# A two-layer graph network on one core: tables in DRAM by partition, source rows placed by VectorE

## The diff under test

The tables of x, h, x1 and the result are laid out in DRAM as they are in SBUF: all rows of partition 0, then all of partition 1, and so on. x is brought into this order on the host, and the result out of it. A store or load of several windows is then one piece per partition. The row of a node in h and x1 is no longer its number; VectorE works it out from the number, in the payload, one piece of 28 tiles at a time (`place_sources`), and GpSimd waits for that instead of for the payload's load. With `SPAN` = 784 rows a partition, node n is at ((n >> 2) & 127) * 784 + (n >> 9) * 4 + (n & 3).

```diff
+SPAN = STORED * BLOCKS
-        def by_window(t):
-            return t.rearrange("(w p c) f -> p w (c f)", p=P, c=BLOCKS)
+        def by_partition(t):
+            return t.rearrange("(p r) f -> p (r f)", p=P)
         def windows(w0, n):
-            return table[:, w0 * WCOLS:(w0 + n) * WCOLS].rearrange("p (w f) -> p w f", f=WCOLS)
+            return slice(w0 * WCOLS, (w0 + n) * WCOLS)
...
-                sp.dma_start(windows(k * X_WINS, n), by_window(x)[:, k * X_WINS:k * X_WINS + n, :])\
-                    .then_inc(s["x_in"], 16)
+                cols = windows(k * X_WINS, n)
+                sp.dma_start(table[:, cols], x[:, cols]).then_inc(s["x_in"], 16)
...
-                    sp.dma_start(by_window(to)[:, done * QUAD:g * QUAD, :], windows(done * QUAD, (g - done) * QUAD))\
-                        .then_inc(stored, 16)
+                    cols = windows(done * QUAD, (g - done) * QUAD)
+                    sp.dma_start(to[:, cols], table[:, cols]).then_inc(stored, 16)
...
-                    pool.wait_ge(s["payload_in"], 16 * (t // PIECE + 1))
+                    pool.wait_ge(s["sources"], t // PIECE + 1)
...
+            def place_sources(m):
+                node = pay[:, m * PIECE * ROW:(m + 1) * PIECE * ROW].rearrange("p (t f) -> p t f", f=ROW)[:, :, 0:1]
+                g = s["source_step"]
+                dve.wait_ge(s["payload_in"], 16 * (m + 1))
+                wait(dve, s["sources"], m)
+                nc.vector.tensor_scalar(source_p[:, :, :], node, 2, P - 1, ALU.arith_shift_right, ALU.bitwise_and)\
+                    .then_inc(g, 1)
+                nc.vector.tensor_scalar(source_w[:, :, :], node, SHIFT, 2, ALU.arith_shift_right,
+                                        ALU.logical_shift_left).then_inc(g, 1)
+                nc.vector.tensor_scalar(source_c[:, :, :], node, BLOCKS - 1, None, ALU.bitwise_and).then_inc(g, 1)
+                dve.wait_ge(g, 4 * m + 3)
+                nc.vector.scalar_tensor_tensor(out=source_p[:, :, :], in0=source_p[:, :, :], scalar=float(SPAN),
+                                               in1=source_w[:, :, :], op0=ALU.mult, op1=ALU.add).then_inc(g, 1)
+                dve.wait_ge(g, 4 * m + 4)
+                nc.vector.tensor_tensor(node, source_p[:, :, :], source_c[:, :, :], ALU.add).then_inc(s["sources"], 1)
+            place_sources(0)
...
+                if t % PIECE == LOT // 2 and t // PIECE + 1 < PIECES:
+                    place_sources(t // PIECE + 1)
```

More of the change, by code:

```diff
@@ L131, in cg_table @@
     return table.reshape(FEAT, FEAT * SPH)
-W_BLOCKS = [(0, 3), (1, 1), (2, 4), (5, 5)]
 W_BLOCKS = [(0, 3), (1, 1), (2, 4), (5, 5)]
@@ L218, in build @@
         part_i = at("part_i", C + 11872, [P, PIECE], i32)
+        source_p = at("source_p", C + 16704, [P, PIECE, 1], i32)
+        source_w = at("source_w", C + 16832, [P, PIECE, 1], i32)
+        source_c = at("source_c", C + 16960, [P, PIECE, 1], i32)
         dx = [at("dx0", C + 12000, [P, GROWS, FEAT]), dx1]
@@ L268, in build @@
                  "hT_ready", "hT_copied", "y_ready", "y_used", "msg_ready",
-                 "x1_stored", "out_stored", "mix_ready", "consts_step", "numbers", "staged", "related"]
+                 "x1_stored", "out_stored", "mix_ready", "consts_step", "numbers", "staged", "sources", "source_step", "related"]
         s = {n: sem(n) for n in names}
@@ L369, in _ @@
             load_feat(1)
-            store(1, x1, s["x1_stored"])
+            store(1, by_partition(x1), s["x1_stored"])
             sp.wait_ge(s["x1_stored"], 16 * len(STORE_ENDS))
@@ L373, in _ @@
                 wait(sp, dn[2]["centred"], n - 1)
-                sp.dma_start(dx[n % 2][:, :, :].rearrange("p (w c) f -> p w (c f)", c=BLOCKS),
-                             by_window(x1)[:, n * GROUP:(n + 1) * GROUP, :]).then_inc(dx_in[n % 2], 16)
+                sp.dma_start(dx[n % 2][:, :, :].rearrange("p r f -> p (r f)"),
+                             by_partition(x1)[:, windows(n * GROUP, GROUP)]).then_inc(dx_in[n % 2], 16)
                 if n >= 2:
@@ L447, in _ @@
                 act.wait_ge(dn[1]["h"], n + 1)
-                act.dma_start(by_window(h_out)[:, n * GROUP:(n + 1) * GROUP, :],
-                              h_new[:, slot, :, :].rearrange("p (w c) f -> p w (c f)", c=BLOCKS))\
-                    .then_inc(h_stored[slot], 16)
+                act.dma_start(by_partition(h_out)[:, windows(n * GROUP, GROUP)],
+                              h_new[:, slot, :, :].rearrange("p r f -> p (r f)")).then_inc(h_stored[slot], 16)
             def copy_hT(q):
@@ L1112 @@
     arrays = {
-        "x": padded(x, TABLE),
+        "x": padded(x, TABLE).reshape(WINS, P, WCOLS).transpose(1, 0, 2).reshape(P, WINS * WCOLS),
         "dst": dst_slots.reshape(P, TILES),
@@ L1128 @@
     rows_out = nc.dram_tensor("sorted_rows", (SLOTS, ROW), mybir.dt.int32, kind="Internal").ap()
-    h_out = nc.dram_tensor("h", (KEPT, FEAT), mybir.dt.float32, kind="Internal").ap()
-    x1 = nc.dram_tensor("x1", (KEPT, FEAT), mybir.dt.float32, kind="Internal").ap()
-    out = nc.dram_tensor("out", (KEPT, FEAT), mybir.dt.float32, kind="ExternalOutput").ap()
+    h_out = nc.dram_tensor("h", (P * SPAN, FEAT), mybir.dt.float32, kind="Internal").ap()
+    x1 = nc.dram_tensor("x1", (P * SPAN, FEAT), mybir.dt.float32, kind="Internal").ap()
+    out = nc.dram_tensor("out", (P, STORED * WCOLS), mybir.dt.float32, kind="ExternalOutput").ap()
     build(nc, *args, rows_out, h_out, x1, out)
     result = run_bass_kernel_spmd(nc, [feeds], core_ids=[0])
-    return result.results[0]["out"][:NODES]
+    rows = result.results[0]["out"].reshape(P, STORED, BLOCKS * FEAT).transpose(1, 0, 2)
+    return rows.reshape(KEPT, FEAT)[:NODES]
```

## The computation

```python
h = jnp.maximum(_layernorm(x, axis=-1), 0.0)
x = x + _L0_gnn_ref(h, edge_index, edge_weight1, edge_attr_3, edge_attr_5, L0_gnn_W)   # h[src], mix, segment_sum by dst
h = jnp.maximum(_layernorm(x, axis=-1), 0.0)
# layer 2
m = jax.nn.relu(h[src] + edge_attr_32)
x = x + (1.0 + eps[0]) * h + jax.ops.segment_sum(m, dst, num_segments=h.shape[0])
```

## Where the time went without the edit

| what | value |
|---|---|
| time, median of 3 | 1723.85 us |
| profiled execution: time, span | 1728.8 us, 1727.0 us |
| VectorE busy | 1306.6 us (76%) |
| GpSimd busy | 1232.1 us (71%) |
| TensorE busy | 904.2 us (52%) |
| ScalarE busy | 853.6 us (49%) |
| chain that ended last, by engine | GpSimd 58%, issue 25%, VectorE 9% |
| DMA moved | 105.18 MB, 268806 packets, 121856 of them under 512 B |

### Its profile

One profiled execution on the slowest core, in us unless ns is written; L12 is line 12 of the kernel. 1 busy time (PEld: TensorE's weight loads), 2 busy tenths in 40 slices (PEclk: granted clock), 3 DMA queues, 4 the chain that ended last, 5 costly groups with the idle time before them and its releaser, 6 DMA issues.

```text
span 1727.0 us, 22085 instructions
## 1 busy us (share of the span) xinstructions
PE 904.2 (52%) x4470; PEld 610.2 (35%) x4470; DVE 1306.6 (76%) x3636; ACT 853.6 (49%) x3824; POOL 1232.1 (71%) x1278
## 2 busy tenths in 40 slices
PE   4665666664001676665666668703434344343477
PEld 2222222221000444443444446603333333333366
DVE  7998999996002887887888888836777877787788
ACT  0000000100002776776776775318878787877863
POOL 3777777777776777777777775677777777777456
PEclk9555555555555656767665758955555555555589
DMA  8931211121002111111112002722222222222037
GB/s 251 278 104 38 57 53 50 49 53 47 16 17 24 18 18 18 21 17 18 18 20 29 14 14 70 223 59 56 50 56 49 60 50 46 56 51 57 12 87 214
DMA packets 268806, 105.18 MB, mean 61 GB/s; under 512 B 121856, under 2 KB 266880, under 8 KB 268672
## 3 DMA queue, kind: packets, MB, share of 16 engines
q1 hardware_dynamic: 205504, 69.38, 16.8%
q0 software_dynamic: 37632, 21.55, 7.0%
q10 hardware_dynamic: 25536, 12.85, 2.7%
HBM read 56.53 MB, written 47.17 MB: 60 GB/s over the span
## 4 chain that ended last, share of the span: by engine, by line
POOL 58%; issue 25%; DVE 9%; PE 4%; DMA 2%; ACT 1%; ACTq 0%; DVEq 0%; POOLq 0%; SPq 0%
POOL h_rows L407 22%; POOL recs L430 19%; POOL sorted_rows L390 17%; PE acc L1042 2%; DVE junk L585 2%; DVE hot L580 1%; DVE table L735 1%; PE acc L1012 1%; DMA meta_i<-sorted_rows 1%; ACT stage L485 1%; DVE table L827 1%; DVE rel L809 1%; DVE y L618 0%; DVE acc L612 0%; PE acc L1017 0%
## 5 line engine op out<-in xcount | busy, mean ns | idle before, releaser
L471 ACT ACTIVATE spots<-recs 128x32 f32<-128x32 f32 x3136 | 680.7, 308 | 141.8 <-DVE recs L775 139.0
L1042 PE MATMUL acc<-spots,oh 128*128 128x128 f32 x2352 | 495.4, 377 | 356.2 <-issue 280.0
L1042 PEld LDWEIGHTS acc<-spots,oh 128*128 128x128 f32 x2352 | 427.8, 273 | 461.8 <-issue 426.2
L390 POOL DMA_INDIRECT sorted_rows<-pay,rows_i x392 | 377.0, 962 | 152.9 <-issue 126.3
L407 POOL DMA_INDIRECT h_rows<-h,meta_i x392 | 380.9, 972 | 123.7 <-issue 118.9
L430 POOL DMA_INDIRECT recs<-x,src_c x392 | 370.8, 946 | 135.8 <-issue 124.4
L735 DVE TENSOR_TENSOR table<-table,acc 128x128 f32 x784 | 218.7, 279 | 77.6 <-PE acc L1042 64.9
L768 DVE TENSOR_TENSOR prod<-y,meta_i 128x576 f32<-128x576 f32 x196 | 147.7, 754 | 96.3 <-PE y L1059 95.8
L1012 PE MATMUL acc<-hot,k 128*128 128x208 f16 x390 | 138.3, 355 | 131.7 <-DVE hot L580 129.9
L1051 PE MATMUL hT_ps<-ident,h_rows 128*128 128x128 f32 x98 | 41.6, 424 | 304.5 <-DMA h_rows<-h,meta_i 304.5
L585 DVE SCALAR_TENSOR_TENSOR junk<-k,bin_f,acc 128x208 f16<-128x208 f16 x392 | 166.0, 424 | 22.6 <-PE acc L1017 18.8
(11 more groups left out here) (87 smaller groups left out, 1078.2 us busy)
## 6 DMA issues: line engine op xcount, KB each, us to landing
h<-h_new ACTq DMA_DIRECT2D x28, 448.0 KB, 3.0
dx<-x SPq DMA_DIRECT2D x28, 448.0 KB
table<-in_x SPq DMA_DIRECT2D x13, 896.0 KB, 6.4
x<-table SPq DMA_DIRECT2D x6, 1792.0 KB, 7.8
out<-table SPq DMA_DIRECT2D x6, 1792.0 KB, 8.0
pay<-in_payload SPq DMA_DIRECT2D x14, 602.0 KB
sorted_rows<-pay,rows_i POOLq DMA_INDIRECT x392
h_rows<-h,meta_i POOLq DMA_INDIRECT x392, 2.4
```

What stands on the lines that cost most here:

```text
L390: pool.indirect_dma_start(rows_out, bass.IndirectOffsetOnAxis(rows_i[:, t:t + 1], 0), pay[:, t * ROW:(t + 1) * ROW], None).then_inc(s["sor ...
L471: last = nc.scalar.activation(spots[:, q % TURNS, j, c, :], recs[:, t, 0:FEAT], ACT.Copy, scale=recs[:, t, FEAT + 1 + c:FEAT + 2 + c])
L1042: last = nc.tensor.matmul(acc[q % TURNS][:, j, :], oh[:, q % TURNS, j, :], spots[:, q % TURNS, j, :, :].rearrange("p c f -> p (c f)"), sta ...
```

## A guess before measuring

The prediction took GpSimd, with its indirect DMAs in the sort and gathers, to bound nearly the whole kernel. It added 2 us for the sort and took 6 us off the tails, about 4 us shorter: 1720 us, range 1713 to 1727.

## Measured

The kernel needs nearly the same time, 0.26% less.

| | median | runs |
|---|---|---|
| before | 1726.42 us (1721.18 to 1731.99) | 20 |
| after | 1721.53 us (1718.56 to 1723.58) | 20 |
| ratio, 95% interval | 0.9974 | [0.9966, 0.9983] |

Over 20 runs the kernel before has a median of 1726.42 us, against 1723.85 us over its first three. The profiled execution after spans 1721.7 us, before 1727.0 us.

A forecast was written before the change was run, and what follows sets the result against it.

The forecast's parts named there:

- The term for the tails: At both layers' ends: longer pieces drain the store backlog sooner, 2 to 4 us off each tail, 6 us together.
- The term for the placing: At GpSimd's wait for VectorE at tile 28: two added pieces lie ahead, so the sort grows by about 2 us.
- What was held to be free: GpSimd's 1176 sort and gather steps stay; loads and h stores lie off the path; most other placing fills VectorE slack.
- The sum: Over the whole kernel: +2 us in the sort and -6 us in the tails, about 4 us shorter.
- The strongest way to the other side: Tails stay at 8.2 us and place_sources costs 2 us or more each time: about 1730 us; slower by over 0.3%: 0.09.

## Looking back

### Why the prediction was right

**The main cause.** The kernel became 0.26% faster (0.9974, interval 0.9966 to 0.9983, about 4.5 us) because the last stores of x1 and of the result drain sooner. Behind the last add of each layer lies a backlog of stores that keeps the DMA engines full. In pieces of 512 bytes full engines move 278 to 291 GB/s, in pieces of 4 to 14 KB 404 to 426 GB/s (rate of a window divided by its DMA share). The tail between the last add of layer 1 and the first gather of layer 2 fell from 8.20 to 5.23 us, the one at the kernel's end from 8.17 to 5.35 us. With the result alone by partition the last tail fell to 4.2 us, that of layer 1 stayed at 8.15 us, and the ratio was 0.9985. With the same layout but 64 unused bytes behind each 512 the tail was 9.4 us and the ratio 1.001. It is the length of the pieces. All seven profiles agree: the tail of layer 1 is 8.11 to 8.35 us in the five with x1 in pieces of 512 bytes and 5.23 us in both others; the last tail is 7.9 to 9.4 us in the four with the result in such pieces and 4.2 to 5.4 us in the other three.

**The term for the tails: right.** The prediction took 6 us off both, and the traces show 2.97 + 2.82 = 5.8 us. It read from a lone store of 448 KB landing in 3.0 us that the last 256 KB, landing in 5.36 us, waits behind others, and that was so. Two details of this term were misread. It took 1.69 us on the chain for SyncE's issue of the last x1 store; it is the rest of SyncE's 2.48 us issue of the store before it, and it costs nothing of its own: with ScalarE issuing the last store in 0.37 us it landed 7.55 us after the last add, against 7.44 us, and the ratio was 1.0006. And it called the new pieces four to seven times longer; in the stores that make the backlog they are 4 to 28 times longer, 2 to 14 KB. The size, 2 to 4 us off each tail, was an estimate without a rate behind it; that it hit is in part luck.

**The term for the placing: right in place, too large by the traces, open by the times.** The prediction put about 2 us on GpSimd's wait for VectorE at tile 28 and nothing on the rest. The wait grew from 1.98 to 2.99 us, and with the placing taken out of the changed kernel it was 2.00; in three other profiles without the placing it was 2.29. The sort's last scatter starts at 529.15 and 529.33 us in two profiles with the placing and at 528.49 to 528.62 in four without: 0.7 us (the profile of the kernel before has 529.44, but at 962 ns a step instead of 958). Two of the fourteen rounds of placing lie ahead of that wait, each about 0.86 us long. The first cost little: the row sums of x behind tile 14 started 33.14 - 32.90 = 0.24 us later, in a kernel whose first scatter was 0.14 us earlier, since VectorE waits for TensorE between tiles there and the round filled part of those waits. So one round and a bit counted, not two. The times leave room for the 2 us: without the placing the changed kernel was faster by 1.5 us by the medians and 2.9 us by the ratios, and with x1 and the result back in node order and the placing kept it was 1.9 us slower than before (interval -0.2 to 4.1).

**What was held to be free: right, with the gather from h open.** The sort's scatters and the gathers from x1 on GpSimd did not change with the layout: 958 ns a scatter and 944 ns a gather from x1 after, 962 and 946 before, 958 and 944 in the run with the result alone by partition. The gather from h takes 377.7 to 382.3 us in four profiles with h in node order and 379.6 to 383.8 us in three with h by partition; the ranges overlap, and a microsecond or two between them can't be told. Loads of x and stores of h in longer pieces gave nothing: with only these two by partition, and the placing, the ratio was 1.0011. VectorE's 118.2 us of waiting at the end of the sort took up the other rounds; 112.2 us are left.

**The sum.** +0.7 - 5.8 = -5.1 us by the traces, -4 predicted, -4.5 measured (interval -5.9 to -2.9). The predicted 1720 us were counted from 1723.85; from the 1726.42 us of 20 runs the same sum gives 1722.4, against 1721.53 measured. The strongest way to the other side had two halves. That something else than the pieces' length held the tails was closed by the run with 64 unused bytes. That the placing costs 2 us or more each time, 14 times, was not seen: without it the changed kernel gained 1.5 to 2.9 us in all.

**A page beside it.** The Trainium skill, in "DMA: Bandwidth & Descriptors", section "Why small descriptors are slow (HBM only)", gives a fixed cost of about 3 cycles a packet beside one cycle per 32 bytes. By that an estimate for 512 bytes is 16 of 19 cycles, 84% of the full rate. The traces agree in the direction, but the rate fell further: 291 of 421 GB/s, both divided by their DMA share, is 69%. The same page's section "Specifications" calls 512 bytes enough for the line rate; here the measurement decides, and it is not.

### What to carry to other kernels

Look at what the DMA engines do in the microseconds behind the last compute of a stage: if their share is 1.0 there, the stage ends with the backlog, and its rate counts more than the latency of the last store. Then lengthen the contiguous pieces of these stores; the same change on transfers that run beside the engine that sets the time gave nothing here. Work put on an engine with 118 us of slack still costs where another engine truly waits for it, so find those waits by name before adding to its queue.

### What the runs showed of the hardware

- Full DMA engines do not mean one rate. By the trace's packet records a piece of a store takes one engine 28.9 ns for 512 bytes, 84 ns for 2 KB, 164 ns for 4 KB, 319 ns for 8 KB and 545 ns for 14 KB (means in the tail of layer 1). For 16 engines that makes 284, 390, 401, 411 and 421 GB/s: most of the gain is made by 2 KB.
- Loads did not follow. In the first 90 us, which load x and the payload, the kernel before moved 268 GB/s at a DMA share of 0.91 and the one after 264 GB/s at 0.83. The longer pieces made the engines less busy but the loads no faster; what limits them was not tried.
- Issuing a store takes SyncE 0.36 us as a rule, but the store before the last took 2.48 us for x1 and 3.96 us for the result, behind a backlog of 512-byte pieces in SyncE's own queue. After the change the longest took 0.78 us, with the engines full too, and ScalarE's issue from another queue took 0.37 us. What holds the issue was not tried. Before the change (least, median and longest ns):

```profile
L364 SPq DMA_DIRECT2D x<-table x9: 359/360/2475, 1065.7 to 1119.0; - x9
L364 SPq DMA_DIRECT2D out<-table x9: 372/373/3960, 1667.6 to 1722.1; - x9
```

- The gather from h varies from one profile to the next by more than the whole change: between 377.7 and 383.8 us busy in seven profiles. Single spans could therefore not be compared; the tails within one trace could.
